# Graph attention on one core: gathers of raw input rows spread over several stages, and attention sums by tile and block in eight PSUM banks

### What does this kernel compute?

```python
def gat_conv(h, src, dst, W, a_src, a_dst, bias):
    g = h @ W
    s = (g * a_src).sum(-1)
    d = (g * a_dst).sum(-1)
    e = leaky_relu(s[src] + d[dst], 0.2)
    m = segment_max(e, dst)
    ex = exp(e - m[dst])
    z = segment_sum(ex, dst)
    return segment_sum(g[src] * (ex / z[dst])[:, None], dst) + bias

h = x @ W_node + b_node
for l in range(2):                      # src, dst with a loop edge at each node
    h = gat_conv(h, src_sl, dst_sl, lyr_W[l], att_src[l], att_dst[l], lyr_bias[l])
x = layernorm(x + h)
x = layernorm(x + gcn(x))               # segment_sum((x @ W)[src] * norm, dst) + b
x = layernorm(x + relational_attention(x))
x = layernorm(x + gated_graph_layer(x))
```

### Which lines change?

Layer 0 gathers rows of the input `x` instead of rows of a table: its weights are applied after the sums, since a weighted sum of rows times a matrix is the matrix product of the weighted sum. `W_node`, `lyr_W[0]` and `lyr_W[1]` are folded (`w_two`, `c_two`), `scol` and `dcol` come from `x` by two folded columns (`w_sd`), and `gat_nodes(0)` is gone. `gat_nodes(1)` becomes `gat_between`, which multiplies the layer's result by the folded weights once; the row-wise bias that POOL built in the second softmax is folded too.

Gathers no longer depend on the first table. The numbers `KEPT` say which groups are gathered where: in layer 0 groups 0 to 13 in the weights' stage, 14 to 101 in the scores, 102 to 111 in the softmax, the other 84 in the sums; in layer 1, 0 to 89 in the scores, 90 to 99 in the softmax, 96 in the sums. All go by a stash of seven slots to `edge_v`, and all 196 groups come back through SP into four buffers.

The sums follow the relational ones: DVE weights each group once and makes 208 one-hots, TensorE adds into eight banks over 208 steps, reading per pair of steps `blkv_row`, `bank_row` and a new table `wslot_row` (where the weighted tile lies), and ScalarE takes 49 blocks. The vt tables are now built in the weights' stage, whose loads ScalarE issues during the stage before.

```diff
+KEEP = 7
+WSLOTS = 16
+KEPT_PREP = 14
+KEPT = ((KEPT_PREP, 102, 112), (0, 90, 100))
...
+        def keep_gathers(pool, tab, n, s_idx, s_land, s_st):
+            def gather(r, k):
+                pool.wait_ge(s_idx[k], r * 16 + 16)
+                if not isinstance(r, int) or r > 0:
+                    pool.wait_ge(s_st[k], r * 16)
...
+        def keep_store(sp, g, r, k, s_land, s_st):
+            sp.wait_ge(s_land[k], r * (16 * GT) + 16 * GT)
+            sp.dma_start(edge_v[bass.ds(g * P, P), :], stash[:, k, :, :].rearrange("p t d -> p (t d)")).then_inc(s_st[k], 16)
...
+                        def bring(g):
+                            if g >= LOADED:
+                                sp.wait_ge(s_wv, g + 1 - LOADED)
+                            if g >= first:
+                                sp.wait_ge(k_st[(g - first) % KEEP], ((g - first) // KEEP + 1) * 16)
+                            sp.dma_start(vr[:, g % LOADED, :, :], edge_v[g * P:(g + 1) * P, :].rearrange("p (t d) -> p t d", d=D)).then_inc(s_val[g % LOADED], 16)
...
+                        for j in range(live):
+                            while c < min(3 * j + LOADED, first + j - 2):
+                                bring(c)
+                                c += 1
+                            keep_store(sp, first + j, j // KEEP, j % KEEP, k_land, k_st)
...
+                                if k % 2 == 0:
+                                    newest = pe.value_load(blkv_row[0:1, bass.ds(n * GT + (2 * GT - 1), 1)], min_val=0, max_val=BLOCKS - 1)
+                                    banks = several(mybir.EngineType.PE, bank_row[0:1, bass.ds(n * GT, 2 * GT)], BANKS - 1)
+                                    slots = several(mybir.EngineType.PE, wslot_row[0:1, bass.ds(n * GT, 2 * GT)], WSLOTS * GT - 1)
+                                    pe.wait_ge(s_ev, newest + 1)
...
-        gat_nodes(0)
         gat_logits(0)
-        segment_softmax("g0_sm", gx[:, 0:1, :], 1, gx[:, 1, :])
+        segment_softmax("g0_sm", gx[:, 0:1, :], 1, gx[:, 1, :], None, (gat_src(0), KEPT[0][1], KEPT[0][2]))
         gat_sums(0)
-        gat_nodes(1)
+        gat_between()
         gat_logits(1)
-        segment_softmax("g1_sm", gx[:, 0:1, :], 1, gx[:, 1, :], lambda pool, st: every_bias(pool, st, b_lyr[1]))
+        segment_softmax("g1_sm", gx[:, 0:1, :], 1, gx[:, 1, :], None, (gat_src(1), KEPT[1][1], KEPT[1][2]))
```

More of the change, by code:

```diff
@@ L148, in row, with load, col, rep @@
             return ap.rearrange("(o f) -> o f", o=1)
+        def load(n, shape, src_ap):
+            t = sb(top, "w_" + n, shape)
+            loads.append((t, src_ap))
+            return t
+        def col(ap):
+            return ap.rearrange("(p o) -> p o", o=1)
+        def rep(ap):
+            return ap.partition_broadcast(P)
+        loads = []
+        w_node = load("node", [P, D], A["L0_gnn_W_node"])
+        b_node = load("b_node", [P, 1], col(A["L0_gnn_b_node"]))
+        w_lyr = load("lyr", [P, 2, D], A["L0_gnn_lyr_W"].rearrange("l k f -> k l f"))
@@ new lines, in build @@
+        loads = [x for x in loads if x[1] is not None]
+        for l in range(2):
+            loads.append((att[:, l, 0:1], col(A["L0_gnn_att_src"][l, :])))
+            loads.append((att[:, l, 1:2], col(A["L0_gnn_att_dst"][l, :])))
+        for i in range(2):
+            loads.append((rel_t[i * TYPES:(i + 1) * TYPES, :], A["L2_gnn_rel_table"]))
+        loads.append((w_xq[:, 0, :], A["L2_gnn_W1"][0:D, :]))
+        loads.append((w_xq[:, 1, :], A["L2_gnn_Wq"]))
+        loads.append((w_kv[:, 0, :], A["L2_gnn_Wk"]))
@@ new lines, in build @@
+        loads.append((w_kv[:, 1, :], A["L2_gnn_Wv"]))
+        for g in range(3):
+            loads.append((b_ih[:, g:g + 1], col(A["L3_gnn_b_ih"][g * D:(g + 1) * D])))
+            loads.append((b_hh[:, g:g + 1], col(A["L3_gnn_b_hh"][g * D:(g + 1) * D])))
+        nv = sb(top, "nv", [P, NBP])
+        w_sd = sb(top, "w_sd", [P, 2])
+        c_sd = sb(top, "c_sd", [P, 2])
+        w_two = sb(top, "w_two", [P, D + 2])
+        c_two = sb(top, "c_two", [P, D + 2])
+        rel_hm = sb(top, "rel_hm", [P, 2 * D], BF16)
@@ L364, in build @@
[L364 to L401, removed]
@@ L719, in gat_logits @@
                 s_u = sem(st, f"g{l}_sum_ready")
-                stash = sb(st, f"g{l}_stash", [P, STASH, GT, D])
-                s_idx = [sem(st, f"g{l}_idx{k}") for k in range(STASH)]
-                s_st = [sem(st, f"g{l}_stashed{k}") for k in range(STASH)]
-                s_land = landed(f"g{l}", STASH)
+                k_idx, k_land, k_st = keep_sems(st, f"g{l}")
+                first, last = KEPT[l][0], KEPT[l][1]
                 LEAD = 2
@@ L1298, in norm_nodes @@
                 s_st = [sem(st, f"{name}_stored{k}") for k in range(2)]
+                s_own = [sem(st, f"{name}_own_rows{q}") for q in range(QUADS)] if fetch is not None else None
                 def four(t, q):
```

1134 lines of the change are left out of this document (558 added, 576 removed).

### Where does the old version spend its time?

How to read it: one execution, slowest core, us unless ns; L and a number is a source line. 1 busy time by engine, 2 the same in 40 slices (tenths; PEclk the granted TensorE clock), 3 DMA queues, 4 the chain that set the end, 5 groups by cost and what they waited for, 6 DMA issues and landing times. The chain is left out here.

```text
span 6618.9 us, 140163 instructions
## 1 busy us (share of the span) xinstructions
PE 4124.2 (62%) x30129; PEld 3325.5 (50%) x30130; DVE 3939.8 (60%) x11800; ACT 1581.8 (24%) x4047; POOL 4203.4 (64%) x4418
## 2 busy tenths in 40 slices
PE   4662476666327664655555999999934674444556
PEld 2552365555326553554554477777724653344443
DVE  3894467799636775444454378878858842223334
ACT  0663001056400002000000355555520130000003
POOL 0677577557767764577776277777742437777770
PEclk6555578855556887655555599999968965555558
DMA  3785333268633331677882266666753622222220
GB/s 83 206 236 163 85 98 96 64 186 238 181 81 97 96 80 53 157 185 176 186 189 63 83 204 205 204 203 204 206 96 108 172 71 53 53 53 51 53 51 19
DMA packets 644412, 841.79 MB, mean 127 GB/s; under 512 B 252468, under 2 KB 356557, under 8 KB 643613
## 3 DMA queue, kind: packets, MB, share of 16 engines
q0 software_dynamic: 140576, 316.92, 19.2%
q1 hardware_dynamic: 354340, 309.73, 16.8%
q10 hardware_dynamic: 149421, 214.33, 11.2%
HBM read 653.15 MB, written 187.34 MB: 127 GB/s over the span
## 5 line engine op out<-in xcount | busy, mean ns | idle before, releaser
L607 POOL DMA_INDIRECT e_values<-gat_tab,src_slot x784 | 830.5, 1059 | 313.7 <-issue 237.8
L1207 PE MATMUL e_pso<-e_wv,e_oh 128*128 128x131 f32 x3904 | 762.0, 355 | 381.6 <-DVE e_wv L1140 281.1
L2336 POOL DMA_INDIRECT s_rows<-rel_tab,s_idx x832 | 816.4, 981 | 288.3 <-issue 247.2
L607 POOL DMA_INDIRECT gcn_rows<-gcn_tab,src_slot x784 | 752.5, 960 | 285.3 <-issue 234.2
L740 POOL DMA_INDIRECT g_stash<-gat_tab,src_slot x784 | 766.2, 977 | 242.7 <-issue 238.4
L607 POOL DMA_INDIRECT ggn_rows<-ggn_tab,src_slot x784 | 748.3, 954 | 266.9 <-issue 234.1
L1207 PEld LDWEIGHTS e_pso<-e_wv,e_oh 128*128 128x128 f32 x3904 | 663.3, 254 | 480.7 <-ACT e_wv L1172 284.9
L1701 PE MATMUL ggn_pso<-ggn_rows,ggn_oh 128*128 x1952 | 479.5, 423 | 496.7 <-SPq L635 471.9
L2009 PE MATMUL gcn_pso<-gcn_rows,gcn_oh 128*128 x1952 | 493.1, 432 | 412.8 <-issue 232.2
L1701 PEld LDWEIGHTS ggn_pso<-ggn_rows,ggn_oh 128*128 128x128 f32 x1952 | 413.0, 313 | 563.7 <-issue 563.7
L890 PE MATMUL g_psc<-g_parts,g_oh 128*128 128x52 bf16 x9408 | 477.8, 222 | 301.7 <-ACT g_oh L766 139.6
(11 more groups left out here) (484 smaller groups left out, 8468.2 us busy)
## 6 DMA issues: line engine op xcount, KB each, us to landing
g_lo_rows<-lo_rows ACTq DMA_DIRECT2D x392, 256.0 KB
oh_dram<-tmp ACTq DMA_DIRECT2D x208, 256.0 KB
s_oh<-oh_dram SPq DMA_DIRECT2D x208, 256.0 KB
edge_v<-acc SPq DMA_DIRECT2D x208, 256.0 KB
r_values<-edge_v SPq DMA_DIRECT2D x208, 256.0 KB
edge_v<-g_stash SPq DMA_DIRECT2D x196, 256.0 KB
e_values<-edge_v SPq DMA_DIRECT2D x196, 256.0 KB, 2.7
tmp<-drel_rows ACTq DMA_DIRECT2D x208, 128.0 KB
```

Of the source, the lines that this page charges most:

```text
L607: pool.indirect_dma_start(rows[:, k, t, :], None, tab[:, :], bass.IndirectOffsetOnAxis(ap=src_slot[:, k, t:t + 1], axis=0)).then_inc(s_row ...
L1207: m = nc.tensor.matmul(ps_o[h][:, 0:D + cols], oh[:, h, t, :], wv[:, h, t, :], start=(t == 0), stop=(t == GT - 1))
L2336: pool.indirect_dma_start(rows[:, k, t, :], None, rel_tab[:, :], bass.IndirectOffsetOnAxis(ap=idx[:, k, t:t + 1], axis=0)).then_inc(s_row[ ...
```

### How fast was the old version?

| | |
|---|---|
| median of 3 runs | 6613.9 us (6594.56 to 6628.84) |
| the profiled execution | 6620.84 us, of which the span from first to last instruction is 6618.9 us |
| PE busy | 4124.2 us (62%) |
| DVE busy | 3939.8 us (60%) |
| ACT busy | 1581.8 us (24%) |
| POOL busy | 4203.4 us (64%) |

### Faster or slower?

The edit saved 2.4% of the run time.

The changed kernel takes 6451.08 us (6444.52 to 6457.98), the kernel before 6614.51 in the same comparison: a ratio of 0.9755, 95% interval 0.9743 to 0.9767, 2.4% faster. The prediction was 6420, with a range of 6385 to 6460. The profiled execution has a span of 6452.7 us, 166 less than before, where -194 was forecast.

A forecast was written before the change was run, and what follows sets the result against it. The attention layers were taken to last as long as POOL's gathers plus the stages in which POOL rests. Stage terms summed to -194 us from the profiled 6620.84, giving 6427, and 6420 for the runs' median; range 6385 to 6460.

The forecast's parts named there:

- Gathers moved out of the bound stages: Scores -50 and -40 us, softmax stages 61 us each (+27 and +19); 56 gathers hidden beneath the weights' stage.
- The sums: Attention sums: layer 0 502 us for 573 (-71), layer 1 562 for 582 (-20), with POOL setting the pace.
- TensorE's pace: Sums loop: 3.90 us a pair, 1.95 a step; POOL sets the pace up to 2.08 a step.
- the slot table's own price: Sums loop: eight more numbers read (0.59 us) and a second address per matmul (0.25, an estimate), per pair.
- The price of a gather: POOL in the sums: 1.251 us per gather plus 0.13 us per us of VectorE instructions reading two SBUF tensors.
- Between the layers: Stage between the two attention layers: from 60.5 us to 50, -10 (0 to -18).
- TensorE's 39.2 remain: Stage between the attention layers: TensorE keeps 39.2 us of work and sets the stage's end.
- GCN: GCN stage: visits begin with the first gathers, POOL's waits on TensorE (46.0 and 3.7 us) vanish, -49 us.
- the ±15: Margin for the first stage, taken as 0, up to 15 us longer or shorter.
- Cheap gathers: Rival, chance 0.11: gathers in the sums cost 1.298 us or less, 42 us less in all, total 6378.
- A slower loop: Rival, chance 0.13: TensorE's sums loop takes 2.4 us a step, 108 us more, total 6528.
- TensorE at the lower clock with its loads uncovered: Rival, chance 0.06: in the sums 2.95 us a step, +287 us, total 6707, deciding against the change.

The follow-up runs named there:

- e4_prep0: Changed kernel with no gathers in the weights' stage; those 14 groups are gathered in layer 0's scores instead: 6517.95 us, ratio 0.985.
- e5_soft0: Changed kernel with no gathers in the two softmax stages; their 10 groups each are gathered in the sums: 6487.6 us, ratio 0.9813.
- e1_ratio: Changed kernel with SyncE bringing 2.5 groups back per gathered group instead of three until it has caught up: 6412.55 us, ratio 0.9694.
- e2_noslot: Changed kernel without TensorE's reads of the slot table in the attention sums, weighted tiles from fixed slots (wrong sums): 6394.81 us, ratio 0.9662.
- e11_no_onehot: e1_ratio without VectorE's one-hots of steps 4 to 195 of the attention sums (wrong sums): 6394.27 us, ratio 0.9684.
- e9_ratio_onehot: e1_ratio with each one-hot made by four VectorE instructions that read one SBUF tensor: 6394.02 us, ratio 0.9681.
- e6_oneload: e1_ratio with TensorE reading a pair's newest block and eight slots in one load of nine numbers: 6486.13 us, ratio 0.981.

### Why the prediction came out as it did

**Gathers moved out of the bound stages: as forecast.** The scores (-51.8 and -39.7 for -50 and -40) and the softmax stages (63.5 and 63.0 for 61) came within 3 us. `e4_prep0` shows that the 56 gathers of the weights' stage are hidden, and `e5_soft0` that those of the softmax win something although they nearly double its length.

**The sums: 11 us short in each layer.** Gathers and tail were right to 2 us. The mis-sized term is TensorE's pace: 3.90 us a pair was reckoned, 4.21 measured while it catches up. The prediction gave the point at which POOL feels it as 2.08 us a step; at 2.1 the waits for index lists came, 12 and 9 us, and `e1_ratio` took just these away. Part of the difference is the slot table's own price, 0.95 instead of 0.84; the rest goes beyond the 3.98 that the same loop needs in the tail. In `e2_noslot` more than that stands between the loop's 3.03 and the 3.9 of the catching up, so the rest is put down to waits; whether for loads or for VectorE, no run separates.

**The price of a gather: the right sum from a rule that doesn't hold.** 0.13 us per us of two-tensor time gave 455 and 515; 453 and 516 were measured, and that is luck: `e1_ratio` has the same two-tensor time with 12 us less, `e11_no_onehot` has half of it at the same 1008 ns, and one-tensor instructions in their place save 5 ns in `e9_ratio_onehot`. The timelines of POOL and VectorE in the changed kernel show why time is the wrong measure:

```profile
904.40 0.68 DVE L1462 TENSOR_TENSOR e_oh<-iota,drel_v 128x512 f32<-128x512 f32 x1
904.90 1.00 POOL L482 DMA_INDIRECT stash<-in_x,src_slot  x1 [0.30 <-issue]
906.15 0.68 DVE L1462 TENSOR_TENSOR e_oh<-iota,drel_v 128x512 f32<-128x512 f32 x1
906.21 1.44 POOL L482 DMA_INDIRECT stash<-in_x,src_slot  x1 [0.30 <-issue]
907.95 0.94 POOL L482 DMA_INDIRECT stash<-in_x,src_slot  x1 [0.30 <-issue]
908.88 0.69 DVE L1461 TENSOR_TENSOR tmp<-e_values,gx 128x512 f32<-128x512 f32 x1
909.20 1.18 POOL L482 DMA_INDIRECT stash<-in_x,src_slot  x1 [0.31 <-DMA src_slot<-src_g]
```

The gather at 904.90 starts with 0.18 us of a one-hot still to run and takes 1.00; with 0.62 left it takes 1.44, with 0.37 of the weighting left 1.18, and with nothing running 0.94. So a gather that starts within such an instruction waits for its end: it takes some 0.82 us plus what is left, and never less than 0.94. This holds within 0.04 us for all 192 gathers of layer 0 in `e1_ratio` that start at least 0.04 us into one, and for 183 of 186 in the changed kernel. About as many meet one in both, then, but with 0.31 us left in the mean in the changed kernel and 0.24 in `e1_ratio`: that is the difference between 1051 and 1008 ns. In `e11_no_onehot` only 84 meet the weighting, with 0.37 left, where in `e1_ratio` 88 meet it with 0.20 and 104 a one-hot. Why the starts fall so stays open.

The statement of the Trainium skill, "GPSIMD Engine Reference", Key points, that POOL and VectorE contend where a VectorE instruction has two SBUF inputs or a 2-port mode, agrees with the runs as to the two inputs. In the scores of the kernel before, the 98 gathers that start within the comparison of two SBUF tensors (L815) take 1091 ns in the mean, and the 98 within a product with a PSUM tensor (L822), with 300 ns left of it, 946. That only two SBUF inputs count, as I used it, the runs don't bear out: a gather of `e9_ratio_onehot` that started with 204 ns left of a one-tensor one-hot took 1020; in which mode it ran no run shows. But these are short, 279 ns in the middle, so the 77 gathers of layer 0 that met one took 958 in the mean.

**Between the layers: 25 us gained, not 10.** The step "TensorE's 39.2 remain" failed, and with it that TensorE "sets the end". Its matmuls became shorter, 420 to 287 ns, as the granted clock of the stage rose from 0.56 to 0.84 (and the stage's row above):

```profile
L927 PE MATMUL n_psc<-w_two,n_xT 128*128 128x130 f32 x104 | 14.5, 287 | 0.0
```

With the clock, 39.2 us became 22.0. It was a sum over a stage at a mixed clock, and not a floor. And in the middle of the stage TensorE waits some 0.36 us for VectorE's rows in each four blocks, so it does not set the pace there. What raised the clock no run shows.

**GCN and the small ones.** POOL's waits on TensorE fell from 49.7 us to 5.5, so the mechanism held and 44 came. The first two stages, the norm and the rest are each 4 or 5 us longer, within the ±15 that the prediction left for the first two and unforeseen for the others. The 4 us of the first two are a difference: the first stage became 16.5 longer (58.5 to 75.0), a little over the 15 allowed, and the second 12.5 shorter (129.5 to 117.0). That the whole lies 28 us off and not 43 is owed to the 15 between the layers that were not foreseen.

**The rivals.** Cheap gathers: not in this kernel; in `e1_ratio` and `e9_ratio_onehot` a part of it came by another way. A slower loop: in small, 2.1 a step; in full in `e6_oneload`. TensorE at the lower clock with its loads uncovered: excluded in the tail by its timeline, where a pair at either level takes 4.22 us.

### What carries over to other kernels?

Look for stages in which the bound engine rests and ask what of its work needs nothing from them: 56 of these gathers were free, and 80 cost some 0.6 of what they cost in the sums (28 us for 45). Where one queue carries loads that wait for a slow consumer and stores that free a fast producer's buffers, set the ratio by the consumer's pace: 2.5 loads for 3 won 38 us here with one number, of which the queue's waits were 21. A price that seems to go with another engine's time can be a wait at the start: look at single instructions of both engines before you scale it. A busy time from a stage whose clock changes is no floor for the stage after the change.

### What did the runs show of the hardware?

A read of nine numbers into registers took 2183 ns in the middle where the nine began at multiples of nine, and 852 ns at multiples of 16 (851 at multiples of 36); eight at multiples of eight took 592, and one 307. A gather of 128 rows took 945 ns on POOL when no VectorE instruction was running at its start. Within an instruction that reads two SBUF tensors it took some 820 ns plus what was left of that, up to 1477; within the product that reads a PSUM tensor, 946. And TensorE's loop, paced by its sequencer, did not feel the clock: 16 matmul passes of 2.06 or 3.85 us gave the same 4.22 us per pair.
